# Top-2 mixture of experts behind a scanned layer: gather and accumulating scatter against matmul sorting, plain scatter and dense combine

**Profiler page.** The page is one execution under the profiler, slowest core; times in us unless marked ns, Lnnn a source line. Parts: engine busy times, 40 slices in busy tenths (PEclk is TensorE's granted clock), DMA queues, the critical chain, the costliest instruction groups (busy, mean ns, idle before and its releaser), DMA issues.

```text
span 368.4 us, 4433 instructions
## 1 busy us (share of the span) xinstructions
PE 244.1 (66%) x1176; PEld 191.6 (52%) x1176; DVE 132.1 (36%) x419; ACT 145.2 (39%) x271; POOL 232.3 (63%) x205
## 2 busy tenths in 40 slices
PE   3177987841699987675976657677666967577500
PEld 3067953411578865563755546555554756465300
DVE  3996359879933321212112121211212121212200
ACT  2043403740423754353544435344443535354200
POOL 3980002013387788887888888888888888784642
PEclk9995989695559998999889999889999889998955
DMA  8910003730212323333332323333232333322221
GB/s 269 471 37 2 0 2 141 229 86 0 24 45 45 39 45 41 47 37 44 44 43 38 44 45 37 46 42 44 38 43 45 38 50 37 44 42 24 23 21 14
DMA packets 24924, 22.18 MB, mean 60 GB/s; under 512 B 7088, under 2 KB 21296, under 8 KB 24784
## 3 DMA queue, kind: packets, MB, share of 16 engines
q0 software_dynamic: 13856, 10.82, 22.2%
q1 hardware_dynamic: 10768, 10.64, 8.2%
q10 hardware_dynamic: 288, 0.58, 0.7%
HBM read 12.32 MB, written 9.71 MB: 60 GB/s over the span
## 4 chain that ended last, share of the span: by engine, by line
POOL 34%; DMA 18%; issue 18%; DVE 14%; PE 11%; ACT 3%; DVEq 0%; SPq 0%; POOLq 0%
POOL out L396 27%; DMA out<-ys,idx 15%; POOL xr L386 7%; DVE stats L568 2%; PE bank L903 2%; DVE xh L599 2%; DMA x_sb<-x 2%; PE bank L896 2%; ACT xh L441 1%; DVE ys L815 1%; DMA xr<-xg,idx 1%; DVE R L771 1%; PE bank L1017 1%; PE bank L1039 1%; PE bank L961 1%
## 5 line engine op out<-in xcount | busy, mean ns | idle before, releaser
L396 POOL DMA_INDIRECT out<-ys,idx x78 | 124.3, 1594 | 35.7 <-issue 18.9
L1039 PE MATMUL bank<-xgT,wst 128*128 128x256 f32 x312 | 94.5, 431 | 60.8 <-DVE xgT L804 60.7
L513 ACT ACTIVATE hsb<-bank,wst 128x256 f32<-128x256 f32 x156 | 71.2, 473 | 122.8 <-PE bank L1039 122.5
L1039 PEld LDWEIGHTS bank<-xgT,wst 128*128 128x128 f32 x312 | 60.0, 213 | 80.5 <-issue 69.8
L386 POOL DMA_INDIRECT xr<-xg,idx x78 | 80.1, 1027 | 30.3 <-issue 23.5
L815 DVE TENSOR_SCALAR ys<-bank,xr 128x128 f32<-128x128 f32 x78 | 23.8, 346 | 180.3 <-DMA out<-ys,idx 177.5
L1047 PE MATMUL bank<-hsb,wst 128*128 128x256 f32 x312 | 75.6, 386 | 0.0
L1047 PEld LDWEIGHTS bank<-hsb,wst 128*128 128x128 f32 x312 | 58.1, 197 | 6.5
L507 ACT ACTIVATE wst<-w_sb 128x1029 f32 x39 | 41.3, 1062 | 9.2 <-issue 9.2
L346 POOL TENSOR_SCALAR xh<-x_sb,mean,rs 128x128 f32<-128x128 f32 x4 | 3.1, 787 | 35.8 <-DVE nmr L593 35.8
L1017 PE MATMUL bank<-O,R 128*128 128x12 f16 (+1 forms) x128 | 13.6, 257 | 11.2 <-DVE O L763 8.8
(11 more groups left out here) (136 smaller groups left out, 199.4 us busy)
## 6 DMA issues: line engine op xcount, KB each, us to landing
w_sb<-wall SPq DMA_DIRECT2D x1, 4116.0 KB, 16.8
x_sb<-x SPq DMA_DIRECT2D x4, 512.0 KB, 6.9
out<-x_sb SPq DMA_DIRECT2D x8, 256.0 KB, 2.0
xg<-xh SPq DMA_DIRECT2D x8, 256.0 KB, 3.8
xr<-xg,idx POOLq DMA_INDIRECT x78, 2.6
out<-ys,idx POOLq DMA_INDIRECT x78, 3.3
p<-pack ACTq DMA_DIRECT2D x1, 336.0 KB, 5.5
p<-pack ACTq DMA_DIRECT2D x1, 226.5 KB, 3.8
```

The source lines that it names most:

```text
L396: nc.gpsimd.indirect_dma_start(out=out, in_=ys[:, b % 2, u, :], in_offset=None, compute_op=ALU.add, out_offset=bass.IndirectOffsetOnAxis(a ...
L513: nc.scalar.activation(hsb[:, c, :], bank[c][:, 0:B], ACT.Relu, bias=wst[:, k % 2, WST - 1 - HC + c:WST - HC + c]).then_inc(s_hidden, 1)
L1039: mm(bank[c][:, 0:B], wst[:, k % 2, c * P:c * P + P], xgT[:, k % 2, :], start=True, stop=True).then_inc(s_hidden_product, 1)
```

**Old kernel.**

- time, median of 3 runs: 368.66 us (368.35 to 370.65)
- profiled execution, span: 368.4 us
- PE busy (weight loads): 244.1 us, 66% (191.6 us, 52%)
- DVE busy: 132.1 us, 36%
- ACT busy: 145.2 us, 39%
- POOL busy: 232.3 us, 63%
- DMA: 24,924 packets, 22.18 MB, 60 GB/s
- the chain that ended last: POOL 34%, DMA 18%, issue 18%, DVE 14%, PE 11%, ACT 3%

**Computes.**

```python
x = x + ssm(layernorm(x))              # u = x W_in' + b_in; h = h A + u Bm'; y = h C' + D
xn = layernorm(x)
gate_probs = softmax(xn @ gate_w.T)    # 8 experts
topk_scores, topk_idx = top_k(gate_probs, 2);  topk_scores /= sum(topk_scores)
h = relu(einsum('td,ehd->teh', xn, w1) + b1)
expert_out = einsum('teh,edh->ted', h, w2) + b2
x = x + einsum('td,te->td', expert_out, combine)
```

**Patch.**

- Blocks have 128 rows, 39 for each half of the tokens (78 in all). The blocks of the first half start when its tokens are routed; the second half's residual, norms, gate, routing and sorting run beside them (`beside`), at the block numbers of the constants.
- Rows reach their expert on chip. For each column of 128 tokens VectorE makes a one-hot of 128 x 256, TensorE multiplies the normalised rows by it (transposed rows sorted by expert inside the column), ScalarE copies them out, and VectorE (5 or 6 experts) and ScalarE (3 or 2) copy, for each column and expert, a window of 128 columns to an address from registers. Consecutive copies of one expert overlap and are ordered. The store of `xg`, the gathers and both transposes of a block are gone.
- Results go, unscaled, to their own rows of an HBM tensor `results` by a plain indirect DMA, from 8 buffers. Per half they are read back by dense loads, multiplied by the shares and added to `x_sb` by VectorE, and stored.
- `w1` with its biases (645 values per partition) is copied to one of three buffers by a DMA within SBUF; `w2` is read in place with a register address. The down product gives rows, not their transpose.

```diff
+NB = (TOP * HTOK + E * (P - 1)) // P
+BLOCKS = HALVES * NB
...
+SPLIT = (5, 6)
...
+WRING = 3
+YRING = 8
+PRING = 4
+BY_VECTOR = 3
...
+OUTPUT_AT = 5
+NORM_AT = {4: 10, 5: 11, 6: 11, 7: 12}
+ROUTE_AT = 14
+SLOTS_AT = 18
+ONEHOT_AT = 21
+PLACE_AT = 23
+COMBINE_AT = NB + 10
...
-            for i in range(TILES):
-                normalised(sp, 1, i)
-                sp.dma_start(xg_v[i, :, :, 0:D], xh[:, i, :, 0:D]).then_inc(s_rows_stored, 16)
-            sp.wait_ge(s_shares, 1)
-            for j in range(J):
-                sp.dma_start(xg_v[:, :, j, D:ROW].rearrange("i q e -> q i e"),
-                             xh[:, :, j, D:ROW]).then_inc(s_rows_stored, 16)
...
+            def stage(b):
+                if b % NB == 0:
+                    sp.wait_ge(s_blocks_known, half(b) + 1)
+                if b >= WRING:
+                    sp.wait_ge(s_ys, b - WRING + 1)
+                e = nc.sync.value_load(bexp_i[0:1, b:b + 1], min_val=0, max_val=E - 1)
+                sp.dma_start(wst[:, b % WRING, :], w1_sb[:, bass.ds(e, 1), :].rearrange("p a n -> p (a n)")
+                             ).then_inc(s_staged[b % WRING], 16)
+
+            def results_in(h):
+                all_results(sp, h)
+                for g in range(HT):
+                    i = HT * h + g
+                    sp.dma_start(y_sb[h][:, :, g, :], res_v[i]).then_inc(s_result_in[i], 16)
+
+            def store(i):
+                sp.wait_ge(s_combined, i + 1)
+                sp.dma_start(out_v[i], x_sb[:, i, :, :].rearrange("q j d -> q (j d)")).then_inc(s_out_stored, 16)
+
+            sp.wait_ge(s_w1_in, 16)
+            sp.wait_ge(s_bias_rows_copied, 3)
+            for b in range(BLOCKS):
+                stage(b)
+                if b == COMBINE_AT:
+                    results_in(0)
+                if b >= COMBINE_AT + 8 and b < COMBINE_AT + 8 + HT:
+                    store(b - COMBINE_AT - 8)
+            results_in(1)
+            for i in range(HT, TILES):
+                store(i)
+            sp.wait_ge(s_out_stored, 16 * TILES)
...
-            def gather(b):
-                if b >= RING:
-                    pool.wait_ge(s_scaled, b - RING + 1)
-                for u in range(UB):
-                    nc.gpsimd.indirect_dma_start(
-                        out=xr[:, b % RING, u, :], out_offset=None, in_=xg,
-                        in_offset=bass.IndirectOffsetOnAxis(ap=idx[:, UB * b + u:UB * b + u + 1], axis=0),
-                    ).then_inc(s_gathered[b % RING], 16)
-
-            def scatter(b):
-                pool.wait_ge(s_scaled, b + 1)
-
-                pool.wait_ge(s_added[(b + 1) % 2], scattered(b - 1))
-                for u in range(UB):
-                    nc.gpsimd.indirect_dma_start(
-                        out=out, in_=ys[:, b % 2, u, :], in_offset=None, compute_op=ALU.add,
-                        out_offset=bass.IndirectOffsetOnAxis(ap=idx[:, UB * b + u:UB * b + u + 1], axis=0),
-                    ).then_inc(s_added[b % 2], 16)
-
-            pool.wait_ge(s_rows_known, 1)
-            pool.wait_ge(s_rows_stored, 16 * (TILES + J))
-            pool.wait_ge(s_added[1], 16 * UB)
-            for b in range(RING - 1):
-                gather(b)
-            pool.wait_ge(s_residual_stored, 16 * TILES)
-            for b in range(NB):
-                if b == 1:
-                    pool.wait_ge(s_rows_known, 2)
-                if b + RING - 1 < NB:
-                    gather(b + RING - 1)
-                scatter(b)
-            for b in (NB - 2, NB - 1):
-                pool.wait_ge(s_added[b % 2], scattered(b))
...
+            for b in range(BLOCKS):
+                if b % NB == 0:
+                    pool.wait_ge(s_rows_known, half(b) + 1)
+                pool.wait_ge(s_ys, b + 1)
+                nc.gpsimd.indirect_dma_start(
+                    out=results, in_=ys[:, b % YRING, :], in_offset=None,
+                    out_offset=bass.IndirectOffsetOnAxis(ap=idx[:, b:b + 1], axis=0),
+                ).then_inc(s_result[b % YRING], 16)
+            all_results(pool, 1)
...
+            def in_order_out(h, p):
+                act.wait_ge(s_sorted, HC16 // 2 * h + p + 1)
+                nc.scalar.activation(in_order[h][:, 2 * p * TOP * P:(2 * p + 2) * TOP * P],
+                                     bank[SORTBANKS[h][p % 2]][:, :], ACT.Identity).then_inc(s_sorted_copied, 1)
...
+                if c == 0:
+                    act.wait_ge(s_cleared, HALVES)
+                    act.wait_ge(s_offsets_known, h + 1)
+                if c % KNOWN == 0:
+                    known[:] = in_registers(ENGINE.Activation, places_s[h], c)
+                act.wait_ge(s_sorted_copied, HC16 // 2 * h + min(c // 2 + 1 + c % 2, HC16 // 2))
+                for src, dst in zip(*known[c % KNOWN]):
+                    steps[0] += 1
+                    if c:
+                        act.wait_ge(s_placed_scalar, steps[0] - (E - SPLIT[h]))
+                    nc.scalar.activation(placed[h][:, bass.ds(dst, P)], in_order[h][:, bass.ds(src, P)],
+                                         ACT.Identity).then_inc(s_placed_scalar, 1)
...
-                e = nc.scalar.value_load(bexp_i[0:1, bass.ds(b, 1)], min_val=0, max_val=E - 1)
-                nc.scalar.activation(wst[:, k % 2, :], w_sb[:, bass.ds(e, 1), :].rearrange("p a n -> p (a n)"),
-                                     ACT.Identity).then_inc(s_weights_staged, 1)
...
+            def hidden(b):
+                act.wait_ge(s_up, b + 1)
                 for c in range(HC):
-                    act.wait_ge(s_hidden_product, HC * b + c + 1)
-                    nc.scalar.activation(hsb[:, c, :], bank[c][:, 0:B], ACT.Relu,
-                                         bias=wst[:, k % 2, WST - 1 - HC + c:WST - HC + c]).then_inc(s_hidden, 1)
-
-
-            act.wait_ge(s_const, CONSTS)
-            for t in ACT_BATCHES:
-                act.wait_ge(s_unit, t + 1)
-                for c in range(CH):
-                    n = (t * CH + c) % COLS
-                    last = nc.scalar.activation(O[:, t, REST, c], O1[:, t % O1BUFS, REST, c], ACT.Copy,
-                                                scale=number32[:, n:n + 1])
-                last.then_inc(s_number_scalar, 1)
-            act.wait_ge(s_weights_in, 16)
-            act.wait_ge(s_experts_known, 1)
-            stage(0, 0)
-            stage(1, 1)
-            act.wait_ge(s_weights_staged, 2)
-            hidden(0, 0)
-            with act.Fori(0, LOOPED // RING) as turn:
-                for k in range(RING):
-                    b = RING * turn + k
-                    hidden(b + 1, k + 1)
-                    act.wait_ge(s_expert_biased, b + 1)
-                    stage(b + 2, k)
-                    act.wait_ge(s_weights_staged, b + 3)
-            for b in range(LOOPED, NB):
-                if b + 1 < NB:
-                    hidden(b + 1, b + 1)
-                if b + 2 < NB:
-                    act.wait_ge(s_expert_biased, b + 1)
-                    stage(b + 2, b)
-                    act.wait_ge(s_weights_staged, b + 3)
+                    last = nc.scalar.activation(hsb[:, b % 2, c, :], bank[UPBANK + b % 2][:, c * P:c * P + P], ACT.Relu,
+                                                bias=wst[:, b % WRING, WB1 + c:WB1 + c + 1])
+                last.then_inc(s_hidden, 1)
...
+            def one_hots(h, p):
+
+                n = HC16 * h + 2 * p
+                dve.wait_ge(s_positions, h + 1)
+                if n >= PRING:
+                    dve.wait_ge(s_sorted, (n - PRING) // 2 + 1)
+                for c in (2 * p, 2 * p + 1):
+                    one = nc.vector.tensor_scalar(onehot[:, c % PRING, :], niota[:, :], pos[:, c:c + 1], None, ALU.is_equal)
+                link(one)
+                for c in (2 * p, 2 * p + 1):
+                    nc.vector.scalar_tensor_tensor(onehot[:, c % PRING, :], niota[:, :], pos[:, HC16 + c:HC16 + c + 1],
+                                                   onehot[:, c % PRING, :], ALU.is_equal, ALU.add).then_inc(s_onehot, 1)
...
+            def place(h, c):
+
+
+                if c == 0:
+                    dve.wait_ge(s_cleared, HALVES)
+                    dve.wait_ge(s_offsets_known, h + 1)
+                if c % KNOWN == 0:
+                    known[:] = in_registers(ENGINE.DVE, places_v[h], c)
+                dve.wait_ge(s_sorted_copied, HC16 // 2 * h + min(c // 2 + 1 + c % 2, HC16 // 2))
+                for src, dst in zip(*known[c % KNOWN]):
+                    steps[0] += 1
+                    if c:
+                        dve.wait_ge(s_placed_vector, steps[0] - SPLIT[h])
+                    nc.vector.tensor_copy(placed[h][:, bass.ds(dst, P)], in_order[h][:, bass.ds(src, P)]
+                                          ).then_inc(s_placed_vector, 1)
...
+            def combine(i):
+                h, g = i // HT, i % HT
+                dve.wait_ge(s_share, 1)
+                dve.wait_ge(s_result_in[i], 16)
```

(263 more changed lines are left out.)

843 lines of the change are left out of this document (414 added, 429 removed).

**Forecast.** The prediction took the loop of blocks, and in it GpSimd, to bound the kernel before, and the ring of three weight buffers to be the new limit. Terms: 115 + 125 + 98 + 20 = 358 us, range 326 to 402 us.

**Effect.** The kernel now needs 19.7% more time.

The kernel takes 441.67 us (median; 437.43 to 450.58), 1.197 times the kernel before (95% interval 1.187 to 1.207): 73 us slower. The page of its profiled execution (span 448.8 us) has these lines: the busy row, the shares of the chain, the costliest groups (busy us, mean ns of one | idle before, releaser), then two of the DMA issues.

The account below looks back on a forecast made before the run.

Parts of the forecast that it names:

- Ahead of the loop: Before the first product: scan, norm, routing and sorting of the first half, forecast to put the first product near 115 us.
- GpSimd leaves the limit: In the loop, GpSimd keeps one plain scatter per 128 rows, put at about 1.4 us with issue.
- TensorE 1.8 us, ScalarE 1.2 us a block, a staging load 3 us: In each block: TensorE's matmuls 1.8 us, ScalarE's four activations about 1.2 us, the weight load with start and landing 3 us.
- 7.5 us for three blocks, 2.5 us each: Second half's loop: load, up, hidden, down, bias and waits around the three weight buffers; 39 blocks cost 98 us.
- First half 125 us: First half's 39 blocks at 3.2 us each, with VectorE and ScalarE delaying results by the other half's routing, one-hots and copies.
- Behind the last block: After the loop: the last block's scatter, the read-back, four combines and stores, 20 us.
- The strongest way to a slower kernel: Register loads and addressed copies: sorting 15 us more, first half's blocks 4 us, 405 us total; slower by over 1% 0.33.
- the saving ahead of the loop: Before the loop, doing the first half alone saves perhaps 20 us of scan, norm and routing.
- the ring's divisor: In the second half's loop, 7.5 us was divided by three weight buffers, giving 2.5 us a block.

**Why the prediction was wrong.**

The main cause of the 441.7 us is the ring of three buffers for the staged expert weights. TensorE issues the down product of a block behind the up product of the next, which itself waits for its weights. A load may start when the result of the block three back is there, and by then only two blocks lie between it and its use. One turn of that circle takes 5.8 us, 2.65 us of it DMA, which makes 2.9 us a block, and every load that lands late is waited for in full. A fourth buffer alone brought the kernel from 441.7 to 382.4 us; with three buffers and a copy by ScalarE of 0.74 us in place of the DMA it took 382.0 us. The second cause is TensorE's register loads, 26 at every 13th block; loading two ahead of each block alone brought it to 421.0 us. Putting the down product ahead of the next up product was no way out: 454.7 us, since the activations then stand between the two in every block. Fourth buffer and single register loads together gave 354.5 us, 0.960 times the kernel before: without these two costs the change would have been faster.

- **Ahead of the loop: the number came out, the working did not.** The forecast was a first product near 115 us; it started at 116.3 us. But the terms named, 20 us saved by doing one half only and 30 to 40 us of one-hots, copies and register loads in place of 17 us, add up to 99 to 109 us. Sorting did take 36 us (first one-hot at 80.1 us), while the one-hot work started only 9 us earlier than the first table's at 89.1 us. The saving was half of what was put down, and a slip in adding hid it.
- **GpSimd leaves the limit: right.** A plain scatter took 0.99 us and the engine waited 319 us for results.
- **TensorE 1.8 us, ScalarE 1.2 us a block, a staging load 3 us: about right.** Two products took 2.06 us with the clock granted, where no others stood between; the four activations 1.14 us; the load 2.7 us (median).
- **"7.5 us for three blocks, 2.5 us each" for the second half: this step failed.** The list of what lies between a freed buffer and its next use was long enough, but it was divided by the number of buffers without asking behind which block's product the waiting result stands. Activations are not even in the circle that ended last; it is result, register, DMA, up, down, 5.82 us for two blocks. The second half took 137 us against 98. Three buffers left nothing for late loads either: with a fourth, TensorE's waits for weights were 23.5 us instead of 73.8.
- **A missing term.** Register loads were counted for VectorE's copies only. TensorE's own took 7.0 to 7.2 us four times in the loop (2.5 us, hidden, the fifth time) and left it idle for 23.5 us.
- **A second missing term.** Reading the first half's results back puts 2 MB into the queue of the weight loads. The load behind it took 7.1 us and TensorE waited 5.6 us; with both costs above gone that wait was still 6.7 us.
- **First half 125 us: the size was right, for another reason.** It took 172 us, the excess from the two causes above; with them gone it took 124 us. The forecast had VectorE and ScalarE carry this half and delay results. There TensorE was busy 106.5 us of the 124, VectorE 60.3 and ScalarE 61.1 us, and TensorE waited 3.1 us for VectorE's results and 13.5 us for weights. The second half then took 93 us against the forecast 98.
- **Behind the last block: right.** The last product ends at 430.1 us, the span at 448.8 us: 19 us against 20.
- **The strongest way to a slower kernel was named wrongly.** It was to be register loads and addressed copies on the sorting side. A copy took 0.23 us on VectorE, and with the two costs gone the first half's blocks took 3.2 us, as forecast for them, and not 4.

The forecast was 358 us and the kernel without the two costs takes 354.5 us. That is closer than the working deserves: the saving ahead of the loop, the read-back and TensorE's share of the first half were wrong or missing, and what they cost was small or offset. What moved the time out of reach were the ring's divisor and TensorE's register loads, together 87.2 us. Two slips in reading the kernel before change nothing: its weight load of 4,116 KB (of 1,024 bytes) in 16.8 us ran at 251 GB/s and not 245, and 39 blocks of 6.41 us are 250 us and not 245.

The pace before was 3.2 us for 128 rows (two blocks of 256 rows in 12.82 us). Why did a kernel that does less on GpSimd not beat it? The new one took 4.0 us: 78 blocks from 116.3 to 430.1 us. One limit was taken away, and the next circle, through a DMA of 2.65 us, was longer. Without the two costs it is 2.8 us.

The Trainium skill, "DMA: Bandwidth & Descriptors", section "Anatomy of one DMA — SWDGE (gpsimd) path", gives for DMAs that GpSimd issues a cost of about 2.0 us plus the bytes over 436 GB/s. Carried over to these loads, which SyncE issues, that is an estimate of 2.76 us for 330 KB (322.0 KB of 1,024 bytes). The trace has a median of 2.7 us, with 2.4 us the shortest and 7.1 us the one behind the read-back, so the median is near it. By that rule the larger part of a load would be its fixed part and smaller weights would have helped little; no run here changed the size.

**What to carry to other kernels.**

Before dividing a circle by the number of buffers, write down the order of instructions on each engine: if the result that frees a buffer is queued behind work that needs the next buffer, one buffer of the ring is lost, and the ring must be one deeper than it looks. A copy of 0.74 us moved from a compute engine to a DMA of 2.7 us needs that depth from the start. Load registers a few at a time where the engine waits anyway, not in a batch ahead of its work. Look at what else goes into the queue of a load that the loop waits for: 2 MB ahead of one load of 330 KB made it take 7 us in every run that staged by DMA.

**What the runs showed of the hardware.**

Register loads have a price worth knowing before they are put ahead of work. One value took 0.27 us on SyncE and 0.30 us on TensorE (medians). On VectorE 20 or 24 values took 1.35 to 2.18 us, some 0.08 us each; this is the line of its loads of window addresses (ns, min/median/max):

```profile
L288 DVEq TENSOR_LOAD <-places_v x16: 1349/1686/2180, 85.7 to 270.1; - x16
```

On TensorE 13 values took either 1.1 to 1.4 us, 0.08 to 0.11 us each as on VectorE, or 3.1 to 4.4 us. Which of the two went by the place of the first value in the table: in all four traces with 26 loads at a time, the loads that start at value 0 and at value 52 were short and those at 13, 26, 39 and 65 long. 0 and 52 are multiples of four values (16 bytes), the others are not, and VectorE's loads all start at such a multiple in their table. That this is the reason is not shown, since no run changed the start alone; but the price is not one of the engine. Tables padded so that each group starts at a multiple of four would be the test.

A long wait costs more than its length. Behind the wait of 5.6 us that ends at 331.9 us the clock was granted at 0.53 in the first window below and at 1.00 in the second, although that one has waits of up to 2.3 us too. These windows are of the change; the last three figures are clock, DMA share and GB/s:

```profile
331.90:335.50 3.60, 3.56 (x17) 3.56 (x18) 0.00 (x0) 1.14 (x4) 0.00 (x0) 0.53 0.03 12
335.50:350.00 14.50, 8.27 (x67) 7.53 (x66) 10.11 (x37) 4.56 (x16) 5.27 (x5) 1.00 0.33 122
```

So the up product behind it took 2.07 us instead of 1.15 us, at 1.2 instead of 2.4 GHz. The up products behind the waits for register loads, at blocks 13, 26, 39 and 65, took 2.07 us as well. The Trainium skill, "TensorE: Matmul & The Clock Gate", section "Part 1: The HAM clock gate (the "warmup" mystery)", says that the throttled state is the default and that activity releases it; the trace agrees, with 0.53 behind the long wait and 1.00 once TensorE had worked again.
